# Two graphs in one core: the last stage's values and context block by block, its rows on VectorE alone

## The edit

TensorE makes, for each block b of the last stage in turn, the own values, the right values and the context. The context of block b takes the term with its own right values last, and only ahead of that term waits for their low part. `SHARED[5]` is gone: VectorE centres, scales, clamps and adds all four blocks of the last stage, one block after the other, and also clamps and adds the four blocks of stage 4 (before: ScalarE and GpSimd). It subtracts the low part of block 0's right values after the scale of stage 4 is complete, and that of block b + 1 late in block b, after step 9 of `soft_block(b)`, between its `affine` and its `add_rows`.

```diff
-TURNS = "nnnn00000000101010111112121212c2223232323c2323333r333"
+LOW_STEP = 9
@@ ring_jobs
-    add("hr", 5, range(NB))
-    add("hs", 5, range(NB))
-    add("c", 5, range(NB))
+    for b in range(NB):
+        for name in ("hs", "hr", "c"):
+            add(name, 5, [b])
...
-SHARED = {2: [2, 3], 3: [3], 5: [0, 1]}
+SHARED = {2: [2, 3], 3: [3]}
@@ GpSimd
-            for b in range(NB):
-                add_rows(4, b)
-            scale_and_shift(5, 0)
-            add_rows(5, 0)
-            scale_and_shift(5, 1)
@@ ScalarE
-            values_hi(5, "hr", hr_hi[1])
-            self_values(5)
             for b in range(NB):
-                act.wait_ge(normed, b + 1)
-                act.activation(rows_of[4][:, b, :], rows_of[4][:, b, :], ACT.Relu).then_inc(clamped, 1)
-            for b in SHARED[5]:
-                ...
+                self_values(5, [b])
+                values_hi(5, "hr", hr_hi[1], [b])
@@ TensorE, context
-                if q >= 4:
-                    pe.wait_ge(*value_low(q, "hr", NB - 1))
+                if q == 4:
+                    pe.wait_ge(*value_low(q, "hr", NB - 1))
...
+                    if q == 5:
+                        terms.append(terms.pop(b + 1))
...
+                            if q == 5 and n == len(terms) - 1:
+                                pe.wait_ge(*value_low(q, "hr", b))
@@ TensorE, end
-            values(5, "hr", 1)
-            values(5, "hs", 2)
-            context(5)
+            for b in range(NB):
+                values(5, "hs", 2, [b])
+                values(5, "hr", 1, [b])
+                context(5, [b])
@@ VectorE
             def soft_block(b):
                 c = slice(b, b + 1)
+                yield from soft_row(5, b)
+                variance = mark(soft_variance(c))
+                centred = centre(5, b)
+                dve.wait_ge(dve_chain, variance)
                 yield from rsqrt_column(ctx_rs[:, c], c)
+                dve.wait_ge(dve_chain, centred)
+                yield from steps(affine(5, b))
+                add_rows(5, b).then_inc(out_ready[1], 1)
+            def first_graph_rows():
+                normed = []
                 for b in range(NB):
+                    normed.append(mark(affine(4, b)))
+                    yield
                 for b in range(NB):
+                    dve.wait_ge(dve_chain, normed[b])
+                    add_rows(4, b).then_inc(out_ready[0], 1)
+                    yield
...
-            values_lo(5, "hr", hr_lo[1], hr_hi[1])
             last_sums = soft_sums(5)
             scaling = soft_scale()
...
             finish(scaling)
             dve.wait_ge(dve_chain, last_sums)
-            turns = {"0": soft_block(0), "1": soft_block(1), "2": soft_block(2), "3": soft_block(3),
-                     "n": norm_first_graph(), "c": centre_last(), "r": add_shared_block(1)}
-            for turn in TURNS:
-                next(turns[turn], None)
+            values_lo(5, "hr", hr_lo[1], hr_hi[1], [0])
+            first_rows = first_graph_rows()
+            for b in range(NB):
+                next(first_rows)
+            for b in range(NB):
+                for step, _ in enumerate(soft_block(b)):
+                    next(first_rows, None)
+                    if step == LOW_STEP and b < NB - 1:
+                        values_lo(5, "hr", hr_lo[1], hr_hi[1], [b + 1])
```

More of the change, by code:

```diff
@@ L215, in gnn_kernel @@
         context_scaled = sem("context_scaled")
-        normed = sem("normed")
         normed_act = sem("normed_act")
@@ L219, in gnn_kernel @@
         shifted = sem("shifted")
-        out_ready_pool = sem("out_ready_pool")
         pre_scaled = sem("pre_scaled")
@@ L240, in gnn_kernel @@
         max_ready = sem("max_ready")
-        clamped = sem("clamped")
         out_ready = [sem(f"out_ready{x}") for x in range(2)]
@@ L359, in _ @@
             sp.dma_start(out[0].rearrange("(b p) h -> p b h", p=P), xres[0][:, :, :]).then_inc(out_done, 16)
[L360 to L365, removed]
+            for b in range(NB):
+                sp.wait_ge(out_ready[1], b + 1)
                 sp.dma_start(out[1, b * P:(b + 1) * P, :], xres[1][:, b, :]).then_inc(out_done, 16)
@@ L418, in mask_adj @@
                     pool.tensor_tensor(own, own, below[:, :], ALU.mult).then_inc(adj_masked, 1)
[L420 to L425, removed]
             def scale_and_shift(q, b):
-                gain, bias = (V_LN_A, V_LN_B) if q < 4 else (V_GAMMA, V_BETA)
                 block = rows_of[q][:, b, :]
                 pool.wait_ge(normed_act, shared_number(q, b))
-                pool.tensor_tensor(block, block, vec[:, gain, :], ALU.mult).then_inc(scaled, 1)
+                pool.tensor_tensor(block, block, vec[:, V_LN_A, :], ALU.mult).then_inc(scaled, 1)
                 pool.wait_ge(scaled, shared_number(q, b))
-                pool.tensor_tensor(block, block, vec[:, bias, :], ALU.add).then_inc(shifted, 1)
+                pool.tensor_tensor(block, block, vec[:, V_LN_B, :], ALU.add).then_inc(shifted, 1)
             pool.wait_ge(xhat_ready_dve, NB - 1)
@@ L1191, in soft_sums @@
                 return mark(dve.scalar_tensor_tensor(zc, exp_total, 1e-10, diag[:, q % 2, :], ALU.mult, ALU.add))
-            moments_done, centred = {}, {}
+            moments_done = {}
             def soft_row(q, b):
@@ L1231, in soft_scale, with soft_block @@
                 yield from rsqrt(ctx_rs)
-            def soft_scale_block(b):
+            def soft_block(b):
                 c = slice(b, b + 1)
-                yield from steps(soft_variance(c))
+                yield from soft_row(5, b)
+                variance = mark(soft_variance(c))
+                centred = centre(5, b)
+                dve.wait_ge(dve_chain, variance)
                 yield from rsqrt_column(ctx_rs[:, c], c)
[L1238 to L1251, removed]
-                for b in range(NB):
[L1254 to L1259, removed]
+                dve.wait_ge(dve_chain, centred)
[3 more added lines that the diff above has]
+                normed = []
+                for b in range(NB):
+                    normed.append(mark(affine(4, b)))
+                    yield
                 for b in range(NB):
[L1262 to L1267, removed]
+                    dve.wait_ge(dve_chain, normed[b])
+                    add_rows(4, b).then_inc(out_ready[0], 1)
+                    yield
             def feature_pre(s, k):
```

## What the kernel has to compute

```python
u = h @ h.T / sqrt(d)                     # h = relu(layernorm(x))
delta = softmax(u) * adjacency
attn = delta / (sum(delta) + 1e-10)
h_left, h_self, h_right = h @ W_left.T + b_left, h @ W_self.T + b_self, h @ W_right.T + b_right
ctx = upper(attn) @ h_left + diag(attn) * h_self + lower(attn) @ h_right
o = (ctx - mean(ctx)) / sqrt(var(ctx) + 1e-12) * gamma + beta
x = x + relu(o)
```

## Where the time went without the edit

| what | value |
|---|---|
| time before, median of 3 runs | 272.09 us |
| the profiled execution's own time | 272.01 us |
| its span on the slowest core (core 0) | 270.5 us |
| spans of the 8 cores | 269.3 to 270.5 us |
| TensorE busy | 252.3 us (93%) |
| VectorE busy | 169.4 us (63%) |
| ScalarE busy | 110.2 us (41%) |
| GpSimd busy | 122.3 us (45%) |
| chain that ended last, whole span | PE 82%, DVE 8%, issue 5%, DMA 2% |

### Profiler output for the unedited kernel

How to read it: one execution, slowest core, us unless ns; L and a number is a source line. 1 busy time by engine, 2 the same in 40 slices (tenths; PEclk the granted TensorE clock), 3 DMA queues, 4 the chain that set the end, 5 groups by cost and what they waited for, 6 DMA issues and landing times.

```text
span 270.5 us, 4912 instructions; the slowest of 8 cores (269.3 to 270.5 us)
## 1 busy us (share of the span) xinstructions
PE 252.3 (93%) x1438; PEld 236.1 (87%) x1438; DVE 169.4 (63%) x508; ACT 110.2 (41%) x201; POOL 122.3 (45%) x136
## 2 busy tenths in 40 slices
PE   5899999999999999999999999999999999999910
PEld 5788699889999889999898999999998999999910
DVE  1648834145648143749437888937967667855895
ACT  2462325553176522275633218732445654224110
POOL 2197007744069800066540625995319643502470
PEclk9999999999999999999999999999999999999995
DMA  6997005924100300000011000000000000000302
GB/s 147 283 298 225 0 4 99 310 87 122 46 2 0 87 0 2 1 2 1 0 44 47 0 0 2 1 0 2 0 0 6 0 0 2 1 2 0 116 30 87
DMA packets 8697, 13.94 MB, mean 52 GB/s; under 512 B 736, under 2 KB 7136, under 8 KB 8672
## 3 DMA queue, kind: packets, MB, share of 16 engines
q1 hardware_dynamic: 8240, 13.05, 16.7%
q10 hardware_dynamic: 432, 0.59, 0.7%
HBM read 12.06 MB, written 1.57 MB: 50 GB/s over the span
## 4 chain that ended last, share of the span: by engine, by line
PE 82%; DVE 8%; issue 5%; DMA 2%; POOL 1%; DVEq 0%; ACT 0%; ACTq 0%; POOLq 0%
PE ring L716 15%; PE ring L718 15%; PE ring L717 15%; PE score L717 7%; PE score L716 7%; PE score L718 7%; PE ring L897 2%; PE ring L772 2%; PE ring L773 2%; PE ring L776 2%; DMA xres<-in_x 2%; PE ring L790 2%; PE score L975 1%; PE ring L822 1%; POOL w_lo L439 1%
## 5 line engine op out<-in xcount | busy, mean ns | idle before, releaser
L409 POOL TENSOR_TENSOR td<-td,adjt 128x512 f32<-128x512 f32 x13 | 16.6, 1292 | 64.5 <-ACT td L536 64.5
L403 POOL TENSOR_TENSOR d_lo<-td,d_hi 128x512 fp32r<-128x512 f32 (+1 forms) x22 | 30.2, 1393 | 14.9 <-ACT d_hi L565 14.9
L716 PE MATMUL ring<-w_hi,ht_hi 128*128 128x384 f32 x96 | 32.3, 337 | 0.0
L718 PE MATMUL ring<-w_hi,ht_lo 128*128 128x384 f32 x96 | 32.3, 337 | 0.0
L717 PE MATMUL ring<-w_lo,ht_hi 128*128 128x384 f32 x96 | 32.3, 336 | 0.0
L716 PE MATMUL score<-ht_hi,mix 128*128 128x256 f32 (+2 forms) x96 | 31.4, 327 | 0.0
L717 PE MATMUL score<-ht_lo,mix 128*128 128x256 f32 (+2 forms) x96 | 31.1, 324 | 0.0
L718 PE MATMUL score<-ht_hi,mix 128*128 128x256 f32 (+2 forms) x96 | 30.9, 322 | 0.0
L1293 DVE TENSOR_TENSOR mix<-ring,mix 128x512 fp32r<-128x512 f32 x24 | 15.8, 687 | 23.4 <-ACT mix L512 23.2
L716 PE MATMUL ring<-hl_hi,d_hi 128*128 128x386 f32 x84 | 28.6, 341 | 0.0
L718 PE MATMUL ring<-hl_hi,d_lo 128*128 128x386 f32 x84 | 28.5, 340 | 0.0
(11 more groups left out here) (184 smaller groups left out, 629.5 us busy)
## 6 DMA issues: line engine op xcount, KB each, us to landing
w_stage<-in_w SPq DMA_DIRECT2D x7, 576.0 KB, 4.9
adjt<-in_adjt SPq DMA_DIRECT2D x2, 1024.0 KB, 9.8
xres<-in_x SPq DMA_DIRECT2D x6, 192.0 KB, 9.0
vec<-in_vec SPq DMA_DIRECT2D x1, 960.0 KB, 11.1
out<-xres SPq DMA_DIRECT2D x1, 768.0 KB, 3.8
out<-xres SPq DMA_DIRECT2D x4, 192.0 KB, 1.9
adjt<-in_w SPq DMA_DIRECT2D x1, 576.0 KB, 9.0
vec<-in_vec SPq DMA_DIRECT2D x1, 576.0 KB, 11.9
```

The source lines that it names most:

```text
L403: pool.tensor_tensor(d_lo[:, J, 0:w], td[:, J, 0:w], d_hi[:, J, 0:w].bitcast(F32), ALU.subtract).then_inc(weight_lo, 1)
L409: pool.tensor_tensor(td[:, J, 0:S], td[:, J, 0:S], adjt[s % 2][:, J, :], ALU.mult).then_inc(weight_done, 1)
L716: pe.matmul(dst, a[0], b[0], start=start, stop=False)
L718: return pe.matmul(dst, a[1], b[0], start=False, stop=stop)
```

## Measured

Slower: a run takes 0.84% more time than it did.

With the change the kernel takes 274.38 us (median of 4 runs, 274.17 to 274.88), against 272.11 us before: 1.0084 times as long, 95% interval 1.007 to 1.0097. It is within 2% and clearly slower, by 2.3 us. One of the four runs of the kernel before, at 298.5 us, fell in the chip's slower state and is left out of the ratio. The profiled execution took 274.33 us.

What follows compares the result with a forecast made beforehand. VectorE, not TensorE, was taken to set the end. Without stalls 4.8 us would be gained; TensorE's stalls of 4.3 us left VectorE ending at 267.7, 0.5 us gained: 271.5 us predicted, range 270.0 to 273.2.

Steps and rivals of the forecast that it cites:

- TensorE would stall for low parts at block 0 and block 1: Last stage: TensorE waits for VectorE's subtractions, about 1.8 us at block 0 and 2.5 us more at block 1.
- about 5.4 us for one block behind the last context: VectorE's tail: 3.35 us to the third root step, 0.5 for centring, 1.5 to 1.7 for last steps, scale and addition.
- the second stall: Block 1's low part comes at about 249.2 us, TensorE wants it at 246.8: 2.5 us more.
- the sum of TensorE's loss: Last stage: stalls at blocks 0 and 1 move TensorE's end from 258.0 by 4.3 to 262.3 us.
- The forecast of 0.5 us gained: Kernel's end: VectorE finishes at 267.7 us instead of 268.2, stalls eating nearly the whole gain.
- The first wait: Block 0's low part is ready at 240.5 us, after stage 4's scale; TensorE wants it at 238.8, stalling about 1.8 us.
- unfavourable case: Small operations stretched beside GpSimd's last subtraction, low parts of blocks 2 and 3 late too, each half a microsecond: 273.3 us.
- The low part of block 3: Last stage: VectorE delivers it just in time, as for block 2, so TensorE has no stall there.
- The step ahead of the stalls: Without stalls VectorE keeps up, only one block follows TensorE: end at 258.0 + 5.4 = 263.4 us, 4.8 us earlier.

## Review

### Why the prediction was wrong

The main cause of the measured outcome: the changed order ties TensorE to the place of a subtraction in VectorE's program. In the last stage TensorE lost 7.4 us, 5.7 of it waiting for the low parts of the right values, which VectorE subtracts and made late, and 1.6 in matmuls at half clock behind the second wait. VectorE's shorter tail behind the last matmul gave back only 4.7. With the same subtractions moved forward in VectorE's order, nothing else changed, the kernel took 271.45 us, ratio 0.9989 to the kernel before, instead of 1.0084.

**Two steps held.** The prediction said that TensorE would stall for low parts at block 0 and block 1, and that VectorE would need about 5.4 us for one block behind the last context. Measured: stalls of 2.85 and 2.40 us, and 5.50 us from VectorE's first row of the last block (265.04 us) to its end (270.54). For the second stall 2.5 us was forecast; both its ends came about 1 us later than forecast, as the first low part had, so its length stayed.

**What failed was the sum of TensorE's loss,** 4.3 us in the prediction ("TensorE ends at 258.0 + 4.3 = 262.3") and 7.4 in the trace. The forecast of 0.5 us gained became 2.7 us lost within the core, counted from the first matmul of the last stage's values. Three terms make the difference:

- The clock was left out, a term put at nothing: it cost 1.57 us. After the second wait matmuls came at 0.32 us instead of 0.175 us, with the granted clock at 0.62. With both waits filled by matmuls that nobody reads, the clock stayed at 1.00, every core was at 36.5 us from the first matmul of the stage to the end, six of them 1.3 us sooner, and the kernel took 273.36 us, ratio 1.0053 instead of 1.0084.
- The first wait was sized at 1.8 us and was 2.85. The first operation of VectorE's scale took 0.90 us, against 0.15 for the same operation in the kernel before, as it now ran beside GpSimd's last subtraction (234.90 to 236.47 us); small waits for its own results made up the rest. The prediction named the stretching only in its unfavourable case, at half a microsecond.
- The low part of block 3 was called just in time and cost 0.48 us. The unfavourable case named this too, at half a microsecond; that of block 2 was in time.

The unfavourable case was put at 273.3 us, but three halves on top of 271.5 make 273.0. Even so it had no clock in it, and the kernel took 274.38.

**The step ahead of the stalls was wrong too.** The prediction gave 263.4 us for VectorE's end without stalls, 4.8 us of gain, by adding one block's 5.4 us to the end of TensorE. With all low parts early the stalls were all but gone (0.5 us left), and only 0.5 us was gained within the core. The addition holds only if VectorE is idle when the last context comes. It was not. It began the first block 4.3 us behind the start of the first context's last matmul, because the scale and four affines of stage 4 stand ahead of it, took 7.1 us for that block and 5.8 for each of the next two, and ended 9.26 us after the last matmul's start. It began its blocks 6.63 us sooner than in the kernel before, but from there on was busy 4.17 us longer (20.49 us against 16.32), since the scale and rows of blocks 0 and 1, the additions of stage 4 and three low parts now lie there, and idle 1.96 us longer between dependent steps, since one block alone waits for its own results. TensorE's stalls had hidden this queue on VectorE; a stall on one engine and a tail on the other cannot be added up, the two have to be walked through together.

**Removing the first wait alone made it worse.** With only block 0's low part moved forward the kernel took 275.46 us, ratio 1.0134. The second low part stayed where it was, TensorE waited 5.1 us in one piece, and the clock fell on every core, on the slowest to 0.55 from 252 to 256 us. On the one core where it stayed down no longer than in the changed kernel VectorE ended 37.7 us after the stage's first matmul, as there (37.8), so the clock made the difference.

**The four additions of stage 4 on VectorE were not the culprit either.** Given back to ScalarE and GpSimd they took 1.9 us out of VectorE's way to block 1's low part, but GpSimd's additions stretched VectorE's operations beside them, the way became 0.6 us longer, and the kernel took 275.77 us, ratio 1.0138. Two cores, on which the clock fell behind the longer second wait, set that time.

### What to carry to other kernels

When one engine's work is cut into blocks so that another can begin earlier, write down for every block at what moment each engine's fixed order delivers what the other waits for. A small operation placed late in a long in-order chain can cost more than its own half microsecond. Moving it forward cost nothing here once all of them were moved; moving the first one alone made the kernel slower. Price a wait of TensorE of two or three microseconds with the clock that may fall behind it, and look at every core, since the clock can fall behind a different wait on each.

### What the runs showed of the hardware

- The clock fell behind a wait of 2.7 or of 2.2 us, and which of the two it was differed between cores that ran the same program with the same timing (the first two low parts 7.8 and 16.4 us after the stage's first matmul on all eight): the first wait on cores 0 and 2, the second on the other six. The slow matmuls behind the first are absorbed by the next wait, those behind the second cost 1.3 us.
- Twelve to fourteen matmuls whose result is not read, in each wait, kept the clock at 1.00 on all cores, and did not delay what came after.
- Three operations of VectorE on 128x4 or 128x1 elements that began beside a GpSimd subtraction or addition took 0.76 to 0.90 us instead of 0.14 to 0.15, and ended with it: the one in the changed kernel at 236.49 us, GpSimd's subtraction at 236.47. Not every small operation was held: with stage 4's rows back on GpSimd, one of 128x1 that reads a PSUM bank took 0.14 us beside an addition.
